# Zero rows written from DRAM during mamba, router logits as fp32r products, and rows turned between the down products

## The chip, the cores and the metric

One core of a Trainium2 chip runs the whole program in one launch. The metric is the device time of one execution in microseconds, as the median of several. An engine of the core is named as in the profile: PE (TensorE), DVE (VectorE), ACT (ScalarE), POOL (GpSimd) and SP (SyncE, which only issues transfers here).

## The reference

Two layers, each a mixer and a feed-forward part, over 4 sequences of 512 rows of 512 numbers. The change lies in the first layer's feed-forward part (a mixture of 32 experts) and touches the first lines of the mixer before it (mamba).

```python
x = x + _L0_attn_ref(_layernorm(x), ...)        # mamba
x = x + _L0_ffn_ref(_layernorm(x), ...)         # router, shared part, experts
x = x + _L1_attn_ref(_layernorm(x), ...)        # attention
x = x + _L1_ffn_ref(_layernorm(x), ...)         # low-rank experts

# _L0_ffn_ref
scores = softmax(x2d @ wg_router.T)             # 32 logits for each row
topk_w, topk_idx = top_k(scores, 6)
pos = cumsum(one_hot(topk_idx)) - 1             # place of each pair within its expert, capacity 768
xe = zeros((E, C, D)).at[flat_idx, safe_pos].add(x_rep)
ye = (silu(xe @ w_gate) * (xe @ w_up)) @ w_down # by expert
y = sum over the 6 of ye[flat_idx, safe_pos] * topk_w
sh = (silu(x2d @ ws_gate) * (x2d @ ws_up)) @ ws_down   # the shared part
return y + sh
```

## The kernel before

The program is a row of stages, `mamba`, `router`, `experts` (twice), `attention` and `low_rank`, with a barrier of all engines between them. Within a stage each engine runs its own instructions in the order in which they are written, and semaphores order the engines against each other; nothing is scheduled by a planner. Transfers that SP issues stand in one queue, in order of issue.

In `router` the residual `xs` stays on chip. A sequence is 4 tiles of 128 rows. `norm` (DVE) makes the normalised rows `r_xn`; SP stores them to the DRAM tensor `xn_rows`, from which the experts gather (L678); `r_xn` has one buffer, so `norm` of the next sequence waits for that store (`xn_stored`) before it writes. `turn` (PE, L894) transposes the rows into PSUM, two banks in turn; ACT makes `r_x_hi` of them (fp32r) and DVE what is left of them, `r_x_lo`. A product in this kernel is three fp32r products: high with high, high with low, low with high. The logits are an exception: `score` (L904) multiplies `r_x_hi` and `r_x_lo`, read as fp32, with the fp32 weights `r_w_r`, 32 products of 32 columns for a sequence, which the profile shows as two PE passes each.

The order on PE for a sequence: gate and up products in 6 tiles `m` (L931 to L933, called gates below), with `places` (L913, L914) ahead of m = 2; then `turn` of the next sequence; then the wait for `h_lo`; four down products of 18 matmuls (L945 to L947); then `score` of the next sequence. On DVE: `choose` (softmax, the six largest, one-hot), `r_h` and `r_h_lo` for each `m`, between them `place` and `norm` of the next sequence, then `rows_low` of the next sequence, and the sums of the down products into `xs`. POOL writes the pairs (row, weight) to the DRAM tensor `slots` by indirect transfers, 24 for a sequence.

The experts read `slots` and `expert_rows` in places that no row was sent to, so zeros must stand there first. At the start of `router` DVE clears two tiles, and SP writes them out: `slots` (L670), the last rows of `expert_rows` (L672), and for each expert two blocks of 128 rows (L674).

Before the first sequence ACT and DVE split the three shared weights into high and low parts (`r_w_hi` L739, `r_w_lo` L874); PE waits for all of them ahead of the first gate.

Of the kernel before, what the change touches and what calls it, by code (L numbers as in the profile page):

```python
# [13 lines left out]
F32 = mybir.dt.float32  # L14
# [69 lines left out]

def mamba(nc, io, xs, cst, tbl, zi):

    with ExitStack() as ctx:
# [43 lines left out]

        cst_ld, tbl_ld, small_ld = sem("cst_ld"), sem("tbl_ld"), sem("small_ld")
        x0_ld, x_ld, dt_ld, z_ld = sem("x0_ld"), sem("x_ld"), sem("dt_ld"), sem("z_ld")
# [447 lines left out]
def router(nc, io, xs, cst, tbl, zi, gslot, most, scattered, dr):  # L583

    with ExitStack() as ctx:
# [12 lines left out]
        w_lo = [sb(f"w_lo{j}", m, F32R) for j, m in enumerate(([P, KD, FS], [P, KD, FS], [P, MS, D]))]  # L598
        zero = sb("zero", [P, 2 * SLOTS // P], U32)
        zrow = sb("zrow", [P, D])  # L600
        st6 = sb("st6", [P, TPS, 6])
# [33 lines left out]
        raw_ld = [sem(f"raw_ld{j}") for j in range(3)]  # L635
        w_ld, prep, zeroed, cleared = sem("w_ld"), sem("prep"), sem("zeroed"), sem("cleared")
        step, pstep = sem("step"), sem("pstep")
# [20 lines left out]
        @block.sync  # L658
        def _(eng):
            eng.dma_start(w_r[:, :, :], io["w_r"].rearrange("(k p) n -> p k n", p=P)).then_inc(w_ld, 16)  # L660
            for j, n in enumerate(("ws_gate", "ws_up")):
                eng.dma_start(raw[j][:, :, :], io[n].rearrange("(k p) n -> p k n", p=P)).then_inc(raw_ld[j], 16)
            whole = FS // P

            eng.wait_ge(prep, 6)
# [15 lines left out]
            eng.wait_ge(cleared, 16 * (CAP // P - COMMON + 1))  # L681

        @block.gpsimd
        def _(eng):
            eng.wait_ge(zeroed, 16)
            with eng.Fori(0, SEQS) as b:
# [12 lines left out]
        def _(eng):  # L699
# [18 lines left out]
            def sequence(b, last):  # L718
# [26 lines left out]
        def _(eng):  # L745
            eng.memset(zero[:, :], 0).then_inc(prep, 1)
            eng.memset(zrow[:, :], 0.0).then_inc(prep, 1)
            eng.memset(raw[2][:, MS - 1, :], 0.0).then_inc(prep, 1)
            eng.memset(C[:, :, :], 0.0).then_inc(prep, 1)
            eng.memset(gslot[:, TILES:, :], 0).then_inc(prep, 1)  # L750
            eng.tensor_copy(tokf[:, :], tok0).then_inc(prep, 1)
            eng.wait_ge(prep, 6)

# [15 lines left out]

            def rows_low(b):  # L770
                for t in range(TPS):
                    eng.wait_ge(x_hi_ready, b * TPS + t + 1)
                    eng.tensor_tensor(x_lo[:, :, chunk(t)], ps[:, t % 2, :].rearrange("p (k n) -> p k n", k=KD),
                                      x_hi[:, :, chunk(t)].bitcast(F32), ALU.subtract).then_inc(x_lo_ready, 1)

# [16 lines left out]
            def choose(b, chain):  # L792

                lg = ps[:, 2, 0:TPS * EXPERTS].rearrange("p (t e) -> p t e", e=EXPERTS)
# [3 lines left out]
                eng.tensor_tensor(pr[:, :, :], lg, spread(mx[:, 0, :].unsqueeze(2), wide), ALU.subtract)\  # L798
                   .then_inc(lg_ready, 1)
# [28 lines left out]
            def place(b, chain):  # L828

                eng.wait_ge(pos_ps, b + 1)  # L830
                chain.done(eng.tensor_copy(C[:, 0, :], C[:, TPS, :]))
                pos = ps[:, 2, P:P + TPS * EXPERTS].rearrange("p (t e) -> p t e", e=EXPERTS)
                chain.done(eng.tensor_tensor(ohp[:, :, :].rearrange("p (t k) e -> p t k e", k=TOP_K),
# [14 lines left out]
            def sequence(b, last):  # L848
# [21 lines left out]
            norm(0, chain)  # L870
            rows_low(0)
            for j in range(3):
# [14 lines left out]
        def _(eng):  # L887
            def turn(b):
                for t in range(TPS):
                    eng.wait_ge(xn_ready, b * TPS + t + 1)  # L890
                    if t >= 2:
                        eng.wait_ge(x_lo_ready, b * TPS + t - 1)
                    for k in range(KD):
                        mm = eng.transpose(ps[:, t % 2, chunk(k)], xn[:, t, chunk(k)], ident)  # L894
                    mm.then_inc(xT_ps, 1)

            def score(b):
                eng.wait_ge(x_lo_ready, b * TPS + TPS)

                eng.wait_ge(slots_ready, b)  # L900
                for t in range(TPS):
                    for k in range(KD):
                        for x in (x_hi, x_lo):
                            mm = eng.matmul(ps[:, 2, t * EXPERTS:(t + 1) * EXPERTS], x[:, k, chunk(t)].bitcast(F32),  # L904
                                            w_r[:, k, :], start=(k == 0 and x is x_hi), stop=(k == KD - 1 and x is x_lo))
                mm.then_inc(lg_ps, 1)

            def places(b):

                eng.wait_ge(m_ready, b + 1)  # L910
                for t in range(TPS):
                    out = ps[:, 2, P + t * EXPERTS:P + (t + 1) * EXPERTS]
                    eng.matmul(out, before, M[:, t, :], start=True, stop=False)  # L913
# [3 lines left out]
            def sequence(b, last):  # L917
# [34 lines left out]

            eng.wait_ge(w_ld, 16)
            turn(0)
            score(0)
# [1251 lines left out]
def program(nc, io):  # L2207
    with ExitStack() as ctx:
# [11 lines left out]
              "slots": nc.dram_tensor("slots", (SLOTS + SEQ * TOP_K, 2), U32).ap()}  # L2220
        mamba(nc, io, xs, cst, tbl, zi)
        router(nc, io, xs, cst, tbl, zi, gslot, most, scattered, dr)
# [58 lines left out]
```

## Time and profile before

| | us |
|---|---|
| median of 3 runs | 3145.69 (3142.33 to 3149.5) |
| the profiled execution | 3143.35 |
| its span, first to last instruction | 3141.6 |
| PE busy | 2848.4 (91%) |
| DVE busy | 1585.4 (50%) |
| ACT busy | 1178.8 (38%) |
| POOL busy | 713.7 (23%) |
| mean granted TensorE clock | 0.944 |

The profile covers one execution. Busy times are of instructions, without waits; PE busy at a granted clock of 0.5 is PE at 1.2 instead of 2.4 GHz. A share over the whole span says little of one stage, so the stages are looked at by themselves.

### The profile page before, as it was taken

What the parts mean: (1) busy time and instruction counts of PE and PEld (TensorE: products, weight loads), DVE (VectorE), ACT (ScalarE), POOL (GpSimd) and SP (SyncE); (2) the same over time, 40 slices, a digit from 0 to 9 for tenths busy, and PEclk for the clock granted to TensorE, in tenths of its full rate; (3) what the DMA queues carried; (4) which work ended last, traced back from release to release, by engine and by line L of the source; (5) the groups of instructions that cost most, each with busy time, mean ns of one, the idle gap of its engine ahead of it and who ended that gap; (6) DMA issues with size and microseconds to landing.
All of it is one profiled execution on the core that took longest, in us unless ns stands there. A gap on an engine that the chain in (4) does not pass through costs nothing. (4 is left out here: it accounts for less than half of the span.)

```text
span 3141.6 us, 40828 instructions
## 1 busy us (share of the span) xinstructions
PE 2848.4 (91%) x14418; PEld 2226.2 (71%) x14418; DVE 1585.4 (50%) x2955; ACT 1178.8 (38%) x2352; POOL 713.7 (23%) x687
## 2 busy tenths in 40 slices
PE   7989899898599979999999999559999999999798
PEld 3655546555477769999999999447777777777554
DVE  5555656645433334444444444136666656666432
ACT  3223222222212124444444444225555555555311
POOL 0422304223213321111111111245133133111000
PEclk9989989898698989999999999779999999999899
DMA  4000000000800046565565655467346255230000
GB/s 154 1 1 1 1 0 0 1 1 0 294 23 14 1 155 209 180 213 185 197 200 179 206 176 198 120 172 156 107 126 157 95 135 148 89 114 28 28 27 27
DMA packets 190751, 322.94 MB, mean 103 GB/s; under 512 B 33248, under 2 KB 83296, under 8 KB 190624
## 3 DMA queue, kind: packets, MB, share of 16 engines
q1 hardware_dynamic: 145056, 228.89, 22.1%
q0 software_dynamic: 27136, 58.84, 8.5%
q10 hardware_dynamic: 18432, 33.56, 2.8%
q8 instruction: 74, 1.21, 0.2%
q14 instruction: 53, 0.43, 0.0%
HBM read 240.99 MB, written 80.25 MB: 102 GB/s over the span
## 5 line engine op out<-in xcount | busy, mean ns | idle before, releaser
L1268 PE MATMUL e_ps<-e_w_hi,e_x_hi 128*128 128x352 f32 x1024 | 354.5, 346 | 0.0
L1270 PE MATMUL e_ps<-e_w_hi,e_x_lo 128*128 128x352 f32 x1024 | 332.6, 325 | 0.0
L1269 PE MATMUL e_ps<-e_w_lo,e_x_hi 128*128 128x352 f32 x1024 | 330.6, 323 | 0.0
L1599 ACT ACTIVATE t_pr<-t_ps,t_nb,t_rs 128x128 f32<-128x128 f32 (+3 forms) x256 | 156.8, 616 | 262.9 <-DVE t_nb L1709 262.5
L1138 ACT ACTIVATE e_x_hi<-e_ps 128x512 fp32r<-128x512 f32 x128 | 76.4, 597 | 321.6 <-PE e_ps L1261 321.6
L1269 PEld LDWEIGHTS e_ps<-e_w_lo,e_x_hi 128*128 128x128 f32 x1024 | 193.7, 189 | 0.0
L1268 PEld LDWEIGHTS e_ps<-e_w_hi,e_x_hi 128*128 128x128 f32 x1024 | 193.6, 189 | 0.0
L1270 PEld LDWEIGHTS e_ps<-e_w_hi,e_x_lo 128*128 128x128 f32 x1024 | 192.1, 188 | 0.0
L1843 PE MATMUL t_ps<-t_w_hi,t_x_hi 128*128 128x512 f32 (+1 forms) x512 | 181.6, 355 | 6.9 <-ACT t_qr L1564 5.3
L1903 PE MATMUL t_ps<-t_kT,t_qT 128*128 128x512 f32 (+3 forms) x512 | 177.3, 445 | 2.9 <-issue 2.9
L493 PE MATMUL a_ps<-a_xnT,a_w_in 128*128 128x512 f32 x384 | 173.9, 616 | 0.0
L1845 PE MATMUL t_ps<-t_w_hi,t_x_lo 128*128 128x512 f32 (+1 forms) x512 | 172.9, 338 | 0.0
L1844 PE MATMUL t_ps<-t_w_lo,t_x_hi 128*128 128x512 f32 (+1 forms) x512 | 172.5, 337 | 0.0
L1215 DVE TENSOR_TENSOR e_h_lo<-e_ps,e_h_hi 128x384 fp32r<-128x384 f32 x128 | 71.3, 557 | 191.3 <-ACT e_h_hi L1158 191.3
L1210 DVE TENSOR_TENSOR e_x_lo<-e_ps,e_x_hi 128x512 fp32r<-128x512 f32 x128 | 88.4, 691 | 156.2 <-ACT e_x_hi L1138 156.2
L1480 POOL DMA_INDIRECT xs<-expert_rows,t_gsp x96 | 150.8, 1570 | 31.3 <-issue 20.3
L1268 PE MATMUL e_ps<-e_w_hi,e_h_hi 128*128 128x512 f32 x384 | 151.8, 395 | 2.0 <-DVE e_h_lo L1215 2.0
L1270 PE MATMUL e_ps<-e_w_hi,e_h_lo 128*128 128x512 f32 x384 | 153.3, 399 | 0.0
L1269 PE MATMUL e_ps<-e_w_lo,e_h_hi 128*128 128x512 f32 x384 | 151.8, 395 | 0.0
L493 PEld LDWEIGHTS a_ps<-a_xnT,a_w_in 128*128 128x128 f32 x384 | 75.9, 199 | 94.9 <-issue 94.9
L1729 DVE TENSOR_TENSOR t_pT_lo<-t_ps,t_pT_hi 128x512 fp32r<-128x512 f32 (+1 forms) x176 | 112.2, 637 | 52.0 <-ACT t_pT_hi L1609 51.6
L1110 POOL DMA_INDIRECT e_xg<-xn_rows,e_idxp x128 | 122.5, 957 | 41.2 <-issue 29.6
(298 smaller groups left out, 6696.2 us busy)
## 6 DMA issues: line engine op xcount, KB each, us to landing
expert_rows<-e_yo ACTq DMA_DIRECT2D x128, 256.0 KB, 4.0
t_w_hi<-att_hi SPq DMA_DIRECT2D x32, 1024.0 KB, 6.3
t_w_lo<-att_lo SPq DMA_DIRECT2D x32, 1024.0 KB, 8.8
e_raw_g<-in_w_gate SPq DMA_DIRECT2D x32, 704.0 KB, 4.4
e_raw_u<-in_w_up SPq DMA_DIRECT2D x32, 704.0 KB
expert_rows<-r_zrow SPq DMA_DIRECT2D x2, 8192.0 KB, 43.8
e_raw_d<-in_w_down SPq DMA_DIRECT2D x32, 512.0 KB, 4.2
e_a_raw<-in_w_att SPq DMA_DIRECT2D x16, 640.0 KB, 9.2
```

Of the source, the lines that this page charges most:

```text
L493: mm = eng.matmul(ps[:, 2 + m % 4, :], w_in[:, k, c0:c0 + P], xnT[:, k, :], start=(k == 0), stop=(k == KD - 1))
L1110: eng.indirect_dma_start(xg[:, q, c, :], None, dr["xn"], bass.IndirectOffsetOnAxis(ap=idxp[:, q, c:c + 1], axis=0))\
L1268: eng.matmul(out, hi, w_hi[w][:, q, k, :], start=(k == 0), stop=False)
L1269: eng.matmul(out, hi, w_lo[w][:, q, k, :], start=False, stop=False)
L1270: mm = eng.matmul(out, lo, w_hi[w][:, q, k, :], start=False, stop=(k == ks - 1))
L1480: eng.indirect_dma_start(xs[:, b * TPS + t, :], None, dr["ye"], bass.IndirectOffsetOnAxis(ap=gsp[:, b * TPS + t, k:k + 1], axis=0), comput ...
L1599: ins = eng.activation(pr[:, (g * NU + u) % PRS, k * w:(k + 1) * w], ps[:, (g * NU + u) % 2, k * w:(k + 1) * w], ACT.Exp, bias=nb[:, c:c + 1],
L1729: eng.tensor_tensor(pT_lo[at].rearrange("p j h n -> p h j n"), ps[:, 2 + (g * NU + u) % 2, 0:nh * (i + 1) * P].rearrange("p (h j n) -> p h ...
L1843: eng.matmul(out, xh, wh, start=(k == 0), stop=False)
L1844: eng.matmul(out, xh, wl, start=False, stop=False)
L1845: mm = eng.matmul(out, xl, wh, start=False, stop=(k == ks - 1))
L1903: eng.matmul(ps[:, bank, k * w:(k + 1) * w], qT[:, par, h, chunk(i)], kT[:, par, 0:w], start=True, stop=False)
```

## The change

Three edits. The zero rows are written by DMA from a new DRAM input of zeros, issued by SP in `mamba` behind mamba's own loads; SP waits for them at the end of `mamba`, and the two zero tiles of `router` are gone. The router's weights are split once into high and low parts side by side (`w_rr`, 64 columns), and a logit is the sum of two halves: `x_hi` times both parts in one fp32r product of 64 columns, `x_lo` times the high part in one of 32; DVE adds the halves in `choose`. And `turn` and `rows_low` of the next sequence are cut into tiles that stand between the down products.

```diff
-def mamba(nc, io, xs, cst, tbl, zi):
+def mamba(nc, io, xs, cst, tbl, zi, dr):
...
             eng.dma_start(tbl[:, :], io["numbers"]).then_inc(tbl_ld, 16)
+
+            eng.dma_start(dr["slots"][0:SLOTS, :].rearrange("(e n) o -> e (n o)", e=EXPERTS),
+                          spread(io["zeros"].bitcast(U32)[0:1, 0:2 * CAP], [EXPERTS, 2 * CAP])).then_inc(cleared, 16)
+            eng.dma_start(dr["ye"][SLOTS:, :].rearrange("(o p) d -> o (p d)", o=1), io["zeros"]).then_inc(cleared, 16)
+            for c in range(COMMON, CAP // P):
+                eng.dma_start(dr["ye"][0:SLOTS, :].rearrange("(e c p) d -> c e (p d)", c=CAP // P, p=P)[c],
+                              spread(io["zeros"], [EXPERTS, P * D])).then_inc(cleared, 16)
             eng.wait_ge(tbl_ld, 16)
+            eng.wait_ge(cleared, 16 * (CAP // P - COMMON + 2))
...
-            eng.dma_start(dr["slots"][0:SLOTS, :].rearrange("(p n) o -> p (n o)", p=P), zero[:, :]).then_inc(zeroed, 16)
-
-            eng.dma_start(dr["ye"][SLOTS:, :], zrow[:, :]).then_inc(cleared, 16)
-            for c in range(COMMON, CAP // P):
-                eng.dma_start(dr["ye"][0:SLOTS, :].rearrange("(e c p) d -> c p e d", c=CAP // P, p=P)[c],
-                              spread(zrow[:, :].unsqueeze(1), [P, EXPERTS, D])).then_inc(cleared, 16)
...
+            eng.wait_ge(w_ld, 16)
+            eng.activation(w_rr[:, :, 0:EXPERTS], w_r[:, :, :], ACT.Copy).then_inc(wr_hi, 1)
             root(0)
             rows_high(0)
...
-            eng.memset(zero[:, :], 0).then_inc(prep, 1)
-            eng.memset(zrow[:, :], 0.0).then_inc(prep, 1)
...
-                chain.done(eng.tensor_reduce(mx[:, 0, :], lg, AX_X, ALU.max))
+                chain.done(eng.tensor_copy(lg[:, :, :], parts[:, :, 0, :]))
+                chain.done(eng.tensor_tensor(lg[:, :, :], lg[:, :, :], parts[:, :, 1, :], ALU.add))
+                chain.done(eng.tensor_reduce(mx[:, 0, :], lg[:, :, :], AX_X, ALU.max))
...
-                if not last:
-                    rows_low(b + 1)
-                for t in range(TPS):
+                for t in range(TPS):
+                    if not last:
+                        for r in ((0, 1), (2,), (3,), ())[t]:
+                            rows_low(b + 1, r)
                     eng.wait_ge(o_ps, b * TPS + t + 1)
...
+            eng.wait_ge(wr_hi, 1)
+            eng.tensor_tensor(w_rr[:, :, EXPERTS:], w_r[:, :, :], w_rr[:, :, 0:EXPERTS].bitcast(F32), ALU.subtract)\
+               .then_inc(wr_lo, 1)
...
                     for k in range(KD):
-                        for x in (x_hi, x_lo):
-                            mm = eng.matmul(ps[:, 2, t * EXPERTS:(t + 1) * EXPERTS], x[:, k, chunk(t)].bitcast(F32),
-                                            w_r[:, k, :], start=(k == 0 and x is x_hi), stop=(k == KD - 1 and x is x_lo))
+                        eng.matmul(ps[:, 2, at:at + 2 * EXPERTS], x_hi[:, k, chunk(t)], w_rr[:, k, :], start=(k == 0), stop=False)
+                        mm = eng.matmul(ps[:, 2, at:at + EXPERTS], x_lo[:, k, chunk(t)], w_rr[:, k, 0:EXPERTS],
+                                        start=False, stop=(k == KD - 1))
...
-                if not last:
-                    turn(b + 1)
-                eng.wait_ge(h_lo_ready, b * MS + MS)
-                for t in range(TPS):
+                for t in range(TPS):
+                    if not last:
+                        for r in ((0, 1), (2,), (3,), ())[t]:
+                            turn(b + 1, r)
+                    if t == 0:
+                        eng.wait_ge(h_lo_ready, b * MS + MS)
                     if t >= 2:
                         eng.wait_ge(x_upd, b * TPS + t - 1)
```

SP's queue in mamba before, from the last weight on (DMA rows are transfers, out<-in, with partitions or rows and sizes; a branch ends the block):

```order
L197 DMA a_w_out<-in_w_out 128x8x512
L198 DMA xs<-in_u 128x12x512
L199 DMA tbl<-in_numbers 128x60
L579 UNCONDITIONAL_BRANCH
L658 UNCONDITIONAL_BRANCH
L660 DMA r_w_r<-in_w_r 128x4x32
```

And in the changed kernel:

```order
L197 DMA a_w_out<-in_w_out 128x8x512
L198 DMA xs<-in_u 128x12x512
L199 DMA tbl<-in_numbers 128x60
L201 DMA slots<-in_zeros 32x1536
L203 DMA expert_rows<-in_zeros 16x4096
L205 DMA expert_rows<-in_zeros 32x4x16384 x2
L587 UNCONDITIONAL_BRANCH
L666 UNCONDITIONAL_BRANCH
L668 DMA r_w_r<-in_w_r 128x4x32
```

The four fills stand ahead of the end of mamba's block, behind all loads that mamba itself waits for.

PE between the gates and the second down product, within the loop over sequences (L894 is the turn, L945 to L947 down), before:

```order
L933 MATMUL r_ps<-r_x_hi,r_w_lo 64x512
L890 ISA
L894 MATMUL r_ps<-cst,r_xn 128x128 x4
L890 REGISTER_ALU
L894 MATMUL r_ps<-cst,r_xn 128x128 x4
L890 REGISTER_ALU
L894 MATMUL r_ps<-cst,r_xn 128x128 x4
L890 REGISTER_ALU
L894 MATMUL r_ps<-cst,r_xn 128x128 x4
L938 REGISTER_ALU
L945 MATMUL r_ps<-r_w_hi,r_h_hi 128x512
```

The changed kernel at the same place (the turn is L899, down L953 to L955):

```order
L939 MATMUL r_ps<-r_x_hi,r_w_lo 64x512
L895 ISA
L899 MATMUL r_ps<-cst,r_xn 128x128 x4
L895 REGISTER_ALU
L899 MATMUL r_ps<-cst,r_xn 128x128 x4
L947 REGISTER_ALU
L953 MATMUL r_ps<-r_w_hi,r_h_hi 128x512
...
L955 MATMUL r_ps<-r_w_hi,r_h_lo 128x512
L895 REGISTER_ALU
L899 MATMUL r_ps<-cst,r_xn 128x128 x4
L953 MATMUL r_ps<-r_w_hi,r_h_hi 128x512
```

Two of the four tiles stay ahead of the first down product, the third stands behind it, and the fourth behind the second.

## Rows read from the trace of the kernel before

**Rows 1.** Windows: us, busy PE, PEld, DVE, ACT, POOL, clock, DMA share, GB/s.

```profile
36.00:785.00 749.00, 658.49 (x2885) 420.11 (x2883) 438.08 (x504) 214.85 (x346) 222.64 (x112) 0.92 0.00 0
791.00:1117.00 326.00, 286.72 (x1250) 226.88 (x1250) 124.93 (x313) 63.85 (x89) 96.23 (x104) 0.85 0.23 80
```

**Rows 2.** What PE waited for in the router: us in total, times, longest.

```profile
PE r_ps L931 <- DVE r_h L781: 20.1, 3, 19.2
```

**Rows 3.** Timeline of DVE, 840 to 863: start, us, what; idle before in brackets.

```profile
860.05 1.97 DVE L767 TENSOR_SCALAR r_xn<-xs,r_mv,r_sd 128x512 f32 x4 [19.30 <-DMA xn_rows<-r_xn]
```

**Rows 4.** Timeline of the SP queue, 788 to 870.

```profile
797.97 23.26 SPq L674 DMA_DIRECT2D expert_rows<-r_zrow  x2
821.60 40.96 SPq L678 DMA_DIRECT2D xn_rows<-r_xn  x2
```

**Rows 5.** Windows: fill; gates after the wait; three turnovers; last gates; 256-column fp32r.

```profile
820.00:843.00 23.00, 23.00 (x106) 18.83 (x105) 13.32 (x44) 5.60 (x8) 5.22 (x6) 0.97 1.05 405
862.67:875.31 12.64, 12.64 (x48) 8.88 (x49) 3.13 (x5) 1.73 (x3) 4.55 (x5) 0.88 0.24 83
899.77:923.03 23.26, 23.26 (x113) 20.69 (x113) 8.26 (x32) 2.19 (x3) 0.00 (x0) 0.78 0.00 1
972.09:996.92 24.83, 24.83 (x113) 22.05 (x113) 8.26 (x32) 2.19 (x3) 0.00 (x0) 0.73 0.00 0
1046.36:1069.62 23.26, 23.26 (x114) 20.67 (x114) 8.26 (x32) 2.19 (x3) 0.00 (x0) 0.78 0.00 0
1071.32:1093.78 22.46, 22.46 (x98) 16.68 (x97) 7.67 (x19) 3.35 (x6) 14.12 (x15) 1.00 0.02 1
2081.09:2082.85 1.76, 1.76 (x17) 1.76 (x16) 0.30 (x2) 0.70 (x4) 0.00 (x0) 1.00 0.04 9
```

**Rows 6.** Timeline of PE at the second sequence's logits.

```profile
900.01 0.39 PE L904 MATMUL r_ps<-r_w_r,r_x_lo 128*128 128x32 f32 x2
900.24 0.39 PE L904 MATMUL r_ps<-r_w_r,r_x_hi 128*128 128x32 f32 x2
```

**Rows 7.** Timeline of the router's start, all engines.

```profile
791.52 0.38 DVE L746 MEMSET r_zero<- 128x384 uint32 x1 [6.24 <-PEq L78]
...
792.50 0.48 DVE L748 MEMSET r_raw<- 128x512 f32 x1
...
803.49 0.63 PE L904 MATMUL r_ps<-r_w_r,r_x_hi 128*128 128x32 f32 x2 [1.41 <-DVE r_x_lo L773]
...
805.18 9.36 DVE L874 TENSOR_TENSOR r_w_lo<-r_raw,r_w_hi 128x2816 fp32r<-128x2816 f32 x3 [1.75 <-ACT r_w_hi L739]
...
808.02 2.76 ACT L739 ACTIVATE r_w_hi<-r_raw 128x3072 fp32r<-128x3072 f32 x1 [0.43 <-DMA r_raw<-in_ws_down]
...
817.16 0.77 PE L931 MATMUL r_ps<-r_x_hi,r_w_hi 128*128 128x512 f32 x1
```

**Rows 8.** Windows of the last stage: score to the second hidden product, three turnovers.

```profile
3018.17:3030.30 12.13, 12.13 (x49) 7.15 (x48) 4.14 (x24) 0.23 (x1) 0.00 (x0) 0.86 0.23 86
3057.90:3071.69 13.79, 13.79 (x49) 8.37 (x48) 4.14 (x24) 0.23 (x1) 0.00 (x0) 0.75 0.20 76
3099.29:3109.73 10.44, 10.44 (x50) 6.57 (x48) 4.15 (x24) 0.23 (x1) 0.00 (x0) 1.00 0.27 100
```

**Rows 9.** Windows: gates' end to logits, first and last of three; last sequence's down.

```profile
875.31:899.77 24.46, 21.87 (x90) 15.71 (x88) 6.61 (x10) 5.18 (x8) 0.00 (x0) 0.93 0.00 1
...
1021.79:1046.36 24.57, 21.98 (x89) 15.75 (x87) 6.61 (x10) 5.18 (x8) 9.28 (x11) 0.93 0.01 1
1096.71:1116.66 19.95, 19.95 (x72) 14.02 (x72) 2.06 (x3) 0.00 (x0) 7.84 (x10) 0.91 0.02 1
```

**Rows 10.** Timeline of PE at the last sequence's first down product.

```profile
1096.71 0.51 PE L945 MATMUL r_ps<-r_w_hi,r_h_hi 128*128 128x512 f32 x1 [2.77 <-DVE r_h_lo L787]
```

**Rows 11.** Timeline of PE in the experts: four transposes between products.

```profile
1502.86 0.60 PE L1261 MATMUL e_ps<-cst,e_xg 128*128 128x128 f32 x4
1503.22 0.41 PE L1268 MATMUL e_ps<-e_w_hi,e_x_hi 128*128 128x352 f32 x1
```

More of the change, by code:

```diff
@@ L132, in mamba @@
         ps = ctx.enter_context(nc.psum_tensor("a_ps", [P, 8, 512], F32))
-        cst_ld, tbl_ld, small_ld = sem("cst_ld"), sem("tbl_ld"), sem("small_ld")
+        cst_ld, tbl_ld, small_ld, cleared = sem("cst_ld"), sem("tbl_ld"), sem("small_ld"), sem("cleared")
         x0_ld, x_ld, dt_ld, z_ld = sem("x0_ld"), sem("x_ld"), sem("dt_ld"), sem("z_ld")
@@ L598, in router @@
         w_lo = [sb(f"w_lo{j}", m, F32R) for j, m in enumerate(([P, KD, FS], [P, KD, FS], [P, MS, D]))]
-        zero = sb("zero", [P, 2 * SLOTS // P], U32)
-        zrow = sb("zrow", [P, D])
+        w_rr = sb("w_rr", [P, KD, 2 * EXPERTS], F32R)
+        lg = sb("lg", [P, TPS, EXPERTS])
         st6 = sb("st6", [P, TPS, 6])
@@ L635, in router @@
         raw_ld = [sem(f"raw_ld{j}") for j in range(3)]
-        w_ld, prep, zeroed, cleared = sem("w_ld"), sem("prep"), sem("zeroed"), sem("cleared")
+        w_ld, prep, wr_hi, wr_lo = sem("w_ld"), sem("prep"), sem("wr_hi"), sem("wr_lo")
         step, pstep = sem("step"), sem("pstep")
@@ L663, in _ @@
             whole = FS // P
-            eng.wait_ge(prep, 6)
+            eng.wait_ge(prep, 4)
             eng.dma_start(raw[2][:, 0:whole, :], io["ws_down"][0:whole * P, :].rearrange("(k p) n -> p k n", p=P))\
@@ L680, in _ @@
             eng.wait_ge(xn_stored, 16 * SEQS)
-            eng.wait_ge(cleared, 16 * (CAP // P - COMMON + 1))
         @block.gpsimd
         def _(eng):
-            eng.wait_ge(zeroed, 16)
             with eng.Fori(0, SEQS) as b:
@@ L751, in _ @@
             eng.tensor_copy(tokf[:, :], tok0).then_inc(prep, 1)
-            eng.wait_ge(prep, 6)
+            eng.wait_ge(prep, 4)
             def norm(b, chain):
@@ L768, in norm, with rows_low @@
                                       ALU.subtract, ALU.mult).then_inc(xn_ready, 1)
-            def rows_low(b):
-                for t in range(TPS):
-                    eng.wait_ge(x_hi_ready, b * TPS + t + 1)
-                    eng.tensor_tensor(x_lo[:, :, chunk(t)], ps[:, t % 2, :].rearrange("p (k n) -> p k n", k=KD),
-                                      x_hi[:, :, chunk(t)].bitcast(F32), ALU.subtract).then_inc(x_lo_ready, 1)
+            def rows_low(b, t):
+                eng.wait_ge(x_hi_ready, b * TPS + t + 1)
+                eng.tensor_tensor(x_lo[:, :, chunk(t)], ps[:, t % 2, :].rearrange("p (k n) -> p k n", k=KD),
+                                  x_hi[:, :, chunk(t)].bitcast(F32), ALU.subtract).then_inc(x_lo_ready, 1)
             def hidden(b, m):
@@ L792, in choose @@
             def choose(b, chain):
-                lg = ps[:, 2, 0:TPS * EXPERTS].rearrange("p (t e) -> p t e", e=EXPERTS)
+                parts = ps[:, 2, 0:TPS * 2 * EXPERTS].rearrange("p (t j e) -> p t j e", j=2, e=EXPERTS)
                 wide = [P, TPS, EXPERTS]
                 eng.wait_ge(lg_ps, b + 1)
-                chain.done(eng.tensor_reduce(mx[:, 0, :], lg, AX_X, ALU.max))
-                eng.tensor_tensor(pr[:, :, :], lg, spread(mx[:, 0, :].unsqueeze(2), wide), ALU.subtract)\
+                chain.done(eng.tensor_copy(lg[:, :, :], parts[:, :, 0, :]))
+                chain.done(eng.tensor_tensor(lg[:, :, :], lg[:, :, :], parts[:, :, 1, :], ALU.add))
+                chain.done(eng.tensor_reduce(mx[:, 0, :], lg[:, :, :], AX_X, ALU.max))
+                eng.tensor_tensor(pr[:, :, :], lg[:, :, :], spread(mx[:, 0, :].unsqueeze(2), wide), ALU.subtract)\
                    .then_inc(lg_ready, 1)
@@ L831, in place @@
                 chain.done(eng.tensor_copy(C[:, 0, :], C[:, TPS, :]))
-                pos = ps[:, 2, P:P + TPS * EXPERTS].rearrange("p (t e) -> p t e", e=EXPERTS)
+                pos = ps[:, 2, 2 * P:2 * P + TPS * EXPERTS].rearrange("p (t e) -> p t e", e=EXPERTS)
                 chain.done(eng.tensor_tensor(ohp[:, :, :].rearrange("p (t k) e -> p t k e", k=TOP_K),
@@ L870, in _ @@
             norm(0, chain)
-            rows_low(0)
+            eng.wait_ge(wr_hi, 1)
+            eng.tensor_tensor(w_rr[:, :, EXPERTS:], w_r[:, :, :], w_rr[:, :, 0:EXPERTS].bitcast(F32), ALU.subtract)\
+               .then_inc(wr_lo, 1)
+            for t in range(TPS):
+                rows_low(0, t)
             for j in range(3):
@@ L887, in _, with turn @@
         def _(eng):
-            def turn(b):
-                for t in range(TPS):
[L890 to L895, printed above, removed]
+            def turn(b, t):
+                eng.wait_ge(xn_ready, b * TPS + t + 1)
+                if t >= 2:
+                    eng.wait_ge(x_lo_ready, b * TPS + t - 1)
+                for k in range(KD):
+                    mm = eng.transpose(ps[:, t % 2, chunk(k)], xn[:, t, chunk(k)], ident)
+                mm.then_inc(xT_ps, 1)
             def score(b):
@@ L901, in score @@
                 for t in range(TPS):
+                    at = 2 * t * EXPERTS
                     for k in range(KD):
-                        for x in (x_hi, x_lo):
-                            mm = eng.matmul(ps[:, 2, t * EXPERTS:(t + 1) * EXPERTS], x[:, k, chunk(t)].bitcast(F32),
-                                            w_r[:, k, :], start=(k == 0 and x is x_hi), stop=(k == KD - 1 and x is x_lo))
+                        eng.matmul(ps[:, 2, at:at + 2 * EXPERTS], x_hi[:, k, chunk(t)], w_rr[:, k, :], start=(k == 0), stop=False)
+                        mm = eng.matmul(ps[:, 2, at:at + EXPERTS], x_lo[:, k, chunk(t)], w_rr[:, k, 0:EXPERTS],
+                                        start=False, stop=(k == KD - 1))
                 mm.then_inc(lg_ps, 1)
@@ L911, in places @@
                 for t in range(TPS):
-                    out = ps[:, 2, P + t * EXPERTS:P + (t + 1) * EXPERTS]
+                    out = ps[:, 2, 2 * P + t * EXPERTS:2 * P + (t + 1) * EXPERTS]
                     eng.matmul(out, before, M[:, t, :], start=True, stop=False)
@@ L951, in sequence @@
                     score(b + 1)
-            eng.wait_ge(w_ld, 16)
-            turn(0)
+            for t in range(TPS):
+                turn(0, t)
+            eng.wait_ge(wr_lo, 1)
             score(0)
@@ L2220, in program @@
               "slots": nc.dram_tensor("slots", (SLOTS + SEQ * TOP_K, 2), U32).ap()}
-        mamba(nc, io, xs, cst, tbl, zi)
+        mamba(nc, io, xs, cst, tbl, zi, dr)
         router(nc, io, xs, cst, tbl, zi, gslot, most, scattered, dr)
@@ L2255 @@
         "u": a["L0_attn_u"].reshape(SEQS * SEQ, D),
-        "consts": constants(), "numbers": numbers(),
+        "consts": constants(), "zeros": np.zeros((1, P * D), np.float32), "numbers": numbers(),
         "w_in": a["L0_attn_W_in"].T, "w_out": a["L0_attn_W_out"].T,
```

## Prediction

> **What bounds the kernel now.** I read the busy shares by stage first [rows 1]: in the router stage (791 to 1117 us) PE is busy for 286.7 of 326 us at a mean granted clock of 0.85, so what PE waits for, and at which of its two levels (1.2 and 2.4 GHz) it runs, is what the stage costs. Every other engine has slack there. The stages behind it start at a barrier, so a shorter router moves all of them forward by as much.
>
> Then PE's waits in that stage [rows 2]. One wait of 19.2 us stands out: the gate products L931 for `r_h`. The timeline of VectorE shows why [rows 3]: `r_xn` of the next sequence (L767) waited 19.30 us for the landing of `xn_rows<-r_xn`, and the product `r_h` that PE needs stands behind it. The SP queue shows why that store was late [rows 4]: the two fills of `expert_rows` held the queue for 23.26 us, and the stores behind them for 40.96 us more. Each writes 32 experts x 128 rows x 2 KB = 8192 KB.
>
> Then the three turnovers between sequences: last down product, logits (L904), first gates. Windows cut from the first logit pass to the first pass of `places` (L913) last 23.26, 24.83 and 23.26 us at a mean clock of 0.78, 0.73 and 0.78 [rows 5]. The 96 gate passes of the last sequence ran wholly at 2.4 GHz and took 22.46 us, so the 48 in such a window are worth 11.23 us. A logit pass starts 0.112 us after the one before it (two passes in 0.22 us, 900.01 to 900.24) [rows 6]; 64 of them are 7.17 us. Time lost to the clock is length x (1 - clock): 23.26 x 0.22 = 5.1 us. 11.23 + 7.17 + 5.1 = 23.5, so the account closes to 0.3 us.
>
> **Term 1: the fills move into mamba: 20.2 us.** All 17.2 MB (2 x 8192 KB, 256 KB and 192 KB) leave the router's SP queue. The store of `xn` is then issued when `r_xn` is written, about 798, behind only the weight loads, the last of which lands at 808.02 [rows 7]; it is needed at 840.8, so it has over 25 us to spare. What is late next is VectorE's own chain place, norm, `r_h`: PE's other two waits there share 20.1 - 19.2 = 0.9 us [rows 2], so 0.5 us remains of the 19.2: 18.7 gained. PE also came back from that wait at 1.2 GHz: 12.64 us at a clock of 0.88 [rows 5] are 1.5 us lost, gained too. Bounds 18.5 to 20.7.
>
> In mamba the fill is hidden by 749 us in which DMA is at 0.00 [rows 1]; SP has nothing else there, and mamba's own loads are ahead of the fills. PE kept its pace beside a fill: all the time busy from 820 to 843, with DMA at 405 GB/s and a clock of 0.97 [rows 5]. One semaphore more to clear costs nothing that counts.
>
> **Term 2: logits in the three turnovers: 21.8 us.** 64 fp32 passes (two for each product) become 32 fp32r products of 64 and 32 columns. No fp32r product under 256 columns is in the trace. Those of 256 columns start every 1.76 / 15 = 0.117 us [rows 5], and fp32 passes of 32 columns every 0.112 us: neither the columns nor the type moved it, so I take 0.112 us, 3.58 us for 32. The clock: the last stage (low_rank) has a score of 32 short passes in the same place, and its three turnovers, from the first of these to the second tile's hidden product, lost 12.13 x 0.14 = 1.7, 13.79 x 0.25 = 3.4 and 0 us [rows 8]. Mean 1.7. A turnover is then 3.58 + 11.23 + 1.7 = 16.5 us, three are 49.6 against 71.35 now. Bounds: no clock lost 26.9 us gained, 3.4 lost each time 16.6.
>
> The Trainium skill ("TensorE: Matmul & The Clock Gate", Back-to-back issue gap) gives about 81 ns for each pair of weight load and matmul of 128 columns in a stream. By it 32 products would take 2.6 us, and the three turnovers would gain 3 us more. No row here goes below the 0.112 us, so the sum keeps that.
>
> VectorE gets two more operations on 128x128 ahead of the maximum (copy of one half, add of the other), about 0.3 us each. PE's gates of m = 0 and 1 (11.2 us) hide them, since `r_h` of m = 1 waits for ACT anyway; exposed they would cost 4 x 0.6 = 2.4 us. `w_rr` is made by one ACT and one VectorE operation while the first rows are turned; PE's new wait for it has only the first logits behind it.
>
> **Term 3: rows turned between the down products: 3.6 us.** Now a boundary lasts from the end of the gates to the first logit 24.46 us in the first of three and 24.57 in the last, 24.4 in the mean [rows 9]: PE turns two row tiles, waits for `r_x_lo`, turns two more, and only then starts down. After the change down waits for `r_h_lo` alone. The last sequence, which has no rows to turn, shows that wait: its gates ended at 1093.78 and down began at 1096.71 [rows 5, 10], so 2.93 us, which cover the first two tiles. Its down took 19.95 us at a clock of 0.91: 18.15 at full clock [rows 9]. The other eight transposes, four at a time between products: four cost 0.36 us in the experts (1502.86 to 1503.22) and slow the next product a little [rows 11]; 0.9 us for both. VectorE's `r_x_lo` of tiles 2 and 3 now stand behind its waits for down products of some 4.5 us each; PE needs them only at the logits, one and two products later. 2.93 + 18.15 + 0.9 = 22.0, plus clock lost on the short wait: 1.8 us in that last sequence, 0 if the granted clock holds; I take 1.2. 23.2 against 24.4: 1.2 us each. Bounds 1.9 (1.8 lost every time) to 7.3.
>
> On the clock, rows first: four transposes in the experts' stream ran at 2.4 GHz [rows 11]. The Trainium skill ("TensorE: Matmul & The Clock Gate", PE-mode transpose) says that transposes do not count as busy for the clock gate. By it the eight would run at half the pace as well, 1.8 instead of 0.9 us, and term 3 would shrink to 0.9 us. The row shows that a busy stream around them is enough, so the sum does not use it.
>
> **Term 4: the start of the router: 3.2 us.** Two memsets fewer put everything 0.98 us earlier (792.50 - 791.52) [rows 7]. The first logits (803.49 to 817.16, all at 1.2 GHz) now set the start of the gates. Halved to 6.8 us they end near 809.3, and the split of the weights is late next: VectorE's three `r_w_lo` ended at 805.18 + 9.36 = 814.54; 0.98 earlier that is 813.6, or 814.1 if the third waits for `r_w_hi` as loaded now (808.02 + 2.76 + 3.3). From 817.16 to about 813.9. PE starts the gates at 1.2 GHz as it does now. Bounds 2.5 to 3.8.
>
> **Sum.** 20.2 + 21.8 + 3.6 + 3.2 = 48.8 us; bounds 39.5 to 58.7. The profiled execution took 3143.35 us (span 3141.6), so it would take 3094.6. The median of the three runs shown is 2.3 us above it: 3097, from 3087 to 3106.
>
> **Rivals.**
> *The fill is not done when mamba is (slower).* SP waits for it ahead of the barrier. 17.2 MB in 749 us need 23 GB/s; at 21.5 GB/s it ends 50 us late and eats the whole gain, and below that the kernel is slower: at 20 GB/s by some 64 us (3210). For it: a copy from DRAM to DRAM in which 16 engines read the same 256 KB is in no row. Against it: 405 GB/s in the fill now [rows 5], seventeen times what is needed. Chance 0.04.
> *The fill disturbs mamba.* Code is loaded by DMA too, and a late block would stop an engine, 5 to 25 us in all: 3102 to 3122. Against it: router and fill shared the DMA engines from 798 on, and PE waited for nothing but the rows above. Chance 0.08.
> *Narrow fp32r products cost double*, as fp32 ones do by their two passes: term 2 falls away, term 4 is 1.0. 48.8 - 21.8 - 2.2 = 24.8 gained: 3121. For it: no narrow one has been seen. Chance 0.05.
> *The store stays late*, behind something else in the queue: term 1 falls away, 3117. Only 4.3 MB of loads are ahead of it. Chance 0.03.
>
> **How the numbers follow.** The sum holds with 0.80, its own range 3087 to 3106. The range 3086 to 3110 leaves out the last two rivals, the first and half of the second, and some 0.03 of the sum's tails: 0.19. A change under 0.2% (6.3 us) is what a measurement of this kernel cannot tell from none. Faster 0.94, the same 0.02, slower 0.04.
>
> **What would show it.** Right: no wait of `r_xn` for `xn_rows`, and gates of the first sequence unbroken but for half a microsecond; DMA busy early in mamba and quiet long before its end; 32 logit products at 0.11 us, turnovers near 16.5 us; down begins 2.9 us behind the gates; the first gate near 814 waits for `r_w_lo`. Wrong: a gap at the end of mamba with SP waiting for `a_cleared`; logit products at 0.22 us at full clock; or 3.4 us lost to the clock in every turnover, which would put the time at 3102.

## The result and the profile after

| | before | changed |
|---|---|---|
| median of four executions, us | 3144.01 (3138.92 to 3149.50) | 3095.91 (3087.75 to 3098.13) |
| ratio, 95% interval | | 0.9844 [0.9827, 0.9861] |
| profiled execution and its span, us | 3143.35, 3141.6 | 3098.13, 3096.3 |
| mamba's last matmul starts at | 783.96 | 789.84 |
| router's last product starts at | 1116.66 | 1072.08 |
| between these two | 332.70 | 282.24 |

The kernel is 48 us faster. In the two profiles the router is 50.5 us shorter, where the prediction's sum was 48.8; mamba ended 5.9 us later, which nothing in the sum foresaw, and the stages behind the router took 0.7 us less: 50.5 - 5.9 + 0.7 = 45.3, the difference of the spans. Two things are to be explained: whether the router's 50.5 us are made up as predicted, and whether the fills cost mamba those 5.9.

The SP queue of the changed kernel, behind mamba's loads (start, us, what):

```profile
28.04 0.66 SPq L201 DMA_DIRECT2D slots<-in_zeros  x1
28.74 0.61 SPq L203 DMA_DIRECT2D expert_rows<-in_zeros  x1
29.39 1.26 SPq L205 DMA_DIRECT2D expert_rows<-in_zeros  x2
...
803.96 171.18 SPq L680 DMA_DIRECT2D xn_rows<-r_xn  x4
```

The two large fills hold the queue for 1.26 us; before, 23.26 [rows 4]. The store of the first sequence's rows goes out at 803.96, at once; its row spans all four stores of the stage, and each of them took SP about 0.4 us. The row of stores in [rows 4] has to be read the same way: its 40.96 us, which the prediction takes for time that the stores held the queue, run from the first store to the second. The first one alone took 20.69 us to issue, from 821.60 on. No term of the sum rests on that. What mamba and the router look like then (windows, columns as in [rows 1]), first the 60 us in which the fills move, then the rest of mamba:

```profile
30.00:90.00 60.00, 47.21 (x111) 21.89 (x110) 39.54 (x64) 22.58 (x39) 7.69 (x5) 0.83 0.93 319
90.00:780.00 690.00, 610.74 (x2770) 399.07 (x2768) 404.70 (x456) 194.35 (x311) 217.73 (x107) 0.92 0.00 0
```

DMA moves 319 GB/s for 60 us and is silent from there on. What PE waits for in the router now:

```profile
PE r_ps L899 <- DVE r_xn L767: 12.0, 1, 12.0
PE r_ps L953 <- DVE r_h_lo L786: 8.5, 4, 2.8
PE r_ps L937 <- DVE r_w_lo L880: 4.5, 1, 4.5
PE r_ps L909 <- issue: 1.5, 1, 1.5
PE r_ps L899 <- DVE r_x_lo L772: 0.7, 1, 0.7
```

The 20.1 us of gates for `r_h` [rows 2] are gone, and VectorE writes the next `r_xn` without a bracket behind it, where it had 19.30 us of `xn_rows` [rows 3]:

```profile
843.54 2.07 DVE L767 TENSOR_SCALAR r_xn<-xs,r_mv,r_sd 128x512 f32 x4
```

Windows of the stretches that the terms speak of: the first sequence's gates from m = 2 (before: 832.03 to 875.31, 43.28 us); the three boundaries, from the end of the gates to the first logit [rows 9]; the three turnovers, from the first logit to the first pass of `places` [rows 5]:

```profile
834.68:857.54 22.86, 22.72 (x99) 16.74 (x98) 12.77 (x33) 6.12 (x9) 14.36 (x15) 1.00 0.14 47
857.54:881.20 23.66, 21.76 (x90) 15.60 (x88) 6.61 (x10) 5.18 (x8) 10.25 (x12) 0.93 0.02 2
922.03:945.69 23.66, 21.76 (x90) 15.61 (x88) 6.61 (x10) 5.18 (x8) 10.30 (x11) 0.93 0.01 1
986.54:1010.18 23.64, 21.74 (x89) 15.59 (x87) 6.61 (x10) 5.18 (x8) 10.27 (x11) 0.93 0.01 1
881.20:897.61 16.41, 16.41 (x81) 13.84 (x81) 8.86 (x34) 2.19 (x3) 0.00 (x0) 0.90 0.00 0
945.69:962.12 16.43, 16.43 (x82) 13.81 (x81) 8.86 (x34) 2.19 (x3) 0.00 (x0) 0.90 0.00 0
1010.18:1025.06 14.88, 14.88 (x81) 12.71 (x81) 8.76 (x34) 2.19 (x3) 0.00 (x0) 1.00 0.00 1
```

The last column but two is the clock: the boundaries lose 23.66 x 0.07 = 1.7 us each, the turnovers 1.6, 1.6 and 0. Such a loss is one low spell, a stretch of a few us in which PE's granted clock is at 1.2 GHz. Two turnovers of the same work with a spell and without one differ by 1.55 us (16.43 and 14.88), so length x (1 - clock) puts the price somewhat high. The timeline of PE shows the narrow fp32r products 0.11 us apart, at 64 columns as at 32:

```profile
881.33 0.26 PE L910 MATMUL r_ps<-r_w_rr,r_x_lo 128*128 128x32 f32 x1
881.44 0.28 PE L909 MATMUL r_ps<-r_w_rr,r_x_hi 128*128 128x64 f32 x1
881.55 0.26 PE L910 MATMUL r_ps<-r_w_rr,r_x_lo 128*128 128x32 f32 x1
```

and the first gate waits for the split weights, as in the prediction's fourth term (before, with no wait, at 817.16 [rows 7]):

```profile
819.95 0.79 PE L937 MATMUL r_ps<-r_x_hi,r_w_hi 128*128 128x512 f32 x1 [4.47 <-DVE r_w_lo L880]
```

### The profile page after: what moved, and what is told of

Its sections match the earlier page's. It is cut to its first block and busy times, and to the rows that moved or that the text cites. A ratio compares the mean times of both kernels' runs of the same rounds, so it can differ in the third digit from the quotient of the medians.

```text
span 3096.3 us, 40580 instructions
## 1 busy us (share of the span) xinstructions
PE 2819.5 (91%) x14290; PEld 2195.3 (71%) x14290; DVE 1586.1 (51%) x2962; ACT 1179.0 (38%) x2353; POOL 715.0 (23%) x687
```

## The experiments

"Router" is the time from the start of mamba's last matmul to the start of the router's last product; it is free of what happens in mamba and behind. Medians are of five executions (before, changed and three products: four); the kernel before, run beside them, had 3142.28, 3142.47 and 3144.66 us in the three sets.

| kernel | median, us (range) | ratio to before, 95% | router, us | mamba's last matmul |
|---|---|---|---|---|
| before | 3144.01 | | 332.70 | 783.96 |
| changed | 3095.91 (3087.75 to 3098.13) | 0.9844 [0.9827, 0.9861] | 282.24 | 789.84 |
| changed, again | 3092.91 (3086.80 to 3097.32) | 0.9841 [0.9824, 0.9857] | 282.25 | 784.25 |
| fills alone | 3118.53 (3116.22 to 3125.52) | 0.9931 [0.9917, 0.9944] | 309.44 | 783.66 |
| logits undone | 3115.71 (3111.93 to 3122.09) | 0.9915 [0.9901, 0.9929] | 305.44 | 788.15 |
| turns undone | 3095.94 (3091.66 to 3096.98) | 0.9846 [0.9832, 0.9859] | 286.12 | 788.57 |
| fills later | 3089.63 (3087.59 to 3092.23) | 0.9831 [0.9818, 0.9845] | 282.24 | 784.24 |
| three products | 3099.02 (3097.74 to 3101.01) | 0.9864 [0.9849, 0.9879] | 292.39 | 782.26 |
| split wait | 3076.46 (3069.49 to 3080.05) | 0.9783 [0.9768, 0.9798] | 266.49 | 788.38 |
| split waits, start too | 3072.13 (3071.16 to 3081.74) | 0.9783 [0.9765, 0.9800] | 262.45 | 789.18 |
| scores between | 3071.91 (3065.31 to 3076.20) | 0.9769 [0.9747, 0.9791] | 260.97 | 787.99 |
| scores between, fills later | 3071.84 (3066.89 to 3076.62) | 0.9769 [0.9748, 0.9791] | 260.97 | 788.36 |

**Fills alone.** The kernel before with only the fills moved.

> The kernel before with the fills alone moved to mamba. Theory A (the fills cost mamba nothing, and the 5.9 us by which mamba ended later in the profile of the changed kernel are clock of that execution): term 1's 20.2 us and the 0.98 us of the two memsets, 3144.0 - 21.2 = 3122.8 us; mamba's last matmul ends about 784.4 us from the span's start as before. Theory B (the fill's 17 MB delay mamba's loads and shift its clock for the rest of the stage): 5.9 us of that are lost again, 3128.7 us, and the last matmul of mamba ends near 790. Both: no wait of the gate products for the rows behind the store of xn (19.2 us before).

The router fell by 23.3 us to 309.44, and mamba's last matmul stood at 783.66, where it was before. Its windows beside the same fill:

```profile
30.00:90.00 60.00, 49.34 (x130) 23.47 (x129) 38.59 (x61) 23.17 (x39) 7.69 (x5) 0.89 0.97 318
831.25:854.11 22.86, 22.71 (x98) 16.74 (x98) 12.78 (x33) 6.13 (x9) 14.37 (x15) 1.00 0.14 47
```

PE does 49.34 us of work in those 60 at 318 GB/s, and did 49.62 without a fill in the kernel before. Theory A holds here. The median is 4.3 us below its 3122.8: the router accounts for 2.1 of them (23.3 for 21.2), and the kernel before, run beside it, stood 1.7 lower than the 3144.0 of that sum.

**Logits undone.** The changed kernel with

```diff
-                        eng.matmul(ps[:, 2, at:at + 2 * EXPERTS], x_hi[:, k, chunk(t)], w_rr[:, k, :], ...)
-                        mm = eng.matmul(ps[:, 2, at:at + EXPERTS], x_lo[:, k, chunk(t)], w_rr[:, k, 0:EXPERTS], ...)
+                        for x in (x_hi, x_lo):
+                            mm = eng.matmul(ps[:, 2, t * EXPERTS:(t + 1) * EXPERTS], x[:, k, chunk(t)].bitcast(F32), w_r[:, k, :], ...)
```

> The changed kernel with the logits as fp32 products again (fills and turns as changed). Theory: term 2 as the trace of the changed kernel has it, three turnovers of 16.4, 16.4 and 14.9 us in place of 71.35 us together, so 23.6 us, and 2.2 us of term 4: 3095.9 + 25.8 = 3121.7 us. By the prediction's own terms (21.8 and 2.2) 3119.9 us. Rival (the shorter logits only hand time to a wait of the first gates on VectorE, which now has two operations more): under 15 us, 3111 us or less.

The router grew by 23.2 us. Between fills alone and turns undone, which differ in the logits too, it is 23.3. That is 2.6 us short of the theory's 25.8 and 0.8 short of the prediction's own 24.0: the three turnovers add up to 69.72 us and not to 71.35, and one boundary of this profile has no low spell. The rival's "under 15" is out.

**Turns undone.** All four turns ahead of the down products again.

> The changed kernel with all four turns ahead of the down products again, and the wait for h_lo behind them. Term 3 as predicted: 3.6 us, 3099.5 us. Term 3 as the trace of the changed kernel has it (each boundary 23.65 us, before 24.4): 2.2 us, 3098.1 us. Rival (the turns between the products cost clock and columns that the stall covered before): no difference, 3095.9 us or less.

The router grew by 3.9 us; between fills alone and logits undone, the other pair that differs in this, by 4.0. The windows of the three boundaries and the three turnovers say where they are:

```profile
856.28:880.70 24.42, 21.83 (x90) 15.90 (x88) 6.62 (x10) 5.18 (x8) 10.31 (x12) 0.93 0.02 1
921.55:945.85 24.30, 21.70 (x89) 15.83 (x88) 6.62 (x10) 5.18 (x8) 10.30 (x11) 0.93 0.01 0
988.27:1012.80 24.53, 21.93 (x90) 15.61 (x88) 6.52 (x10) 5.18 (x8) 10.30 (x11) 0.93 0.01 0
880.70:897.14 16.44, 16.44 (x81) 13.96 (x81) 8.85 (x34) 2.19 (x3) 0.00 (x0) 0.90 0.00 0
945.85:963.85 18.00, 18.00 (x81) 15.22 (x81) 8.85 (x34) 2.19 (x3) 0.00 (x0) 0.81 0.00 0
1012.80:1029.21 16.41, 16.41 (x81) 13.79 (x81) 8.76 (x34) 2.19 (x3) 0.00 (x0) 0.90 0.01 1
```

The boundaries are 0.76, 0.64 and 0.89 us longer than in the changed kernel, 2.3 together. The rest is clock: 3.1 us more in the turnovers (18.00 and 16.41 us at 0.81 and 0.90, where the changed kernel's had 16.43 at 0.90 and 14.88 at 1.00), and 1.5 less in the last down products (18.4 us, 19.9 in the changed kernel). Such spells move between executions (below). By the median the turns can't be told from nothing: 3095.94 against 3093.36 over the nine executions of the changed kernel.

**Fills later, and the changed kernel again.** In the first, SP waits for the first sequence's sums before it issues the fills (they went out at 271.79 us, not at 200 as expected). The second has no edit.

```diff
             eng.wait_ge(tbl_ld, 16)
+            eng.wait_ge(x_upd, TPS)
             eng.dma_start(dr["slots"][0:SLOTS, :]...
```

> The changed kernel with the fills issued only when the first sequence of mamba is through (SyncE waits for its four additions to xs, about 200 us into the span) in place of right behind the loads. Theory B (the fills right behind the loads make mamba later): w_out lands 16.2 us after its issue again in place of 17.7, ScalarE's first dt operation starts near 27.9 us in place of 29.3, and mamba gets back what it lost, up to 5.9 us: 3090 us. Theory A (clock of that execution alone): 3096 us, mamba's end as likely at 784 as at 790.

> The changed kernel itself once more, unedited, for its mamba. Theory A (the late end of mamba, 789.8 us, belongs to that one execution, whose first load of rows landed after 25.9 us in place of 22.9 before any fill was issued): executions differ among themselves, the median falls between 3089.6 us (fills later) and 3095.9 us, and mamba's last matmul may start anywhere from 783.5 to 790 us. Theory B (the fills behind the loads cost mamba time): median 3095.9 us again, above the 3089.6 us of the fills issued later by more than the scatter, and mamba ends at 788 us or later. Both: the router takes 282.2 us from mamba's last matmul to its own last one.

The changed kernel in a second profile: the window of the fills, then from the timeline the last sum of mamba and the end of the router:

```profile
30.00:90.00 60.00, 49.85 (x130) 23.54 (x129) 38.33 (x60) 23.14 (x39) 7.69 (x5) 0.89 0.94 318
```

```profile
784.88 0.69 DVE L345 TENSOR_TENSOR xs<-xs,a_ps 128x512 f32<-128x512 f32 x1 [12.72 <-PE a_ps L465]
1066.50 0.41 PE L972 MATMUL r_ps<-r_C,cst 128*128 128x32 f32 x2
```

The same program, fills included, ended mamba at 784.88 here and at 790.47 in the first profile, where the row of that sum is

```profile
790.47 0.69 DVE L345 TENSOR_TENSOR xs<-xs,a_ps 128x512 f32<-128x512 f32 x1 [12.74 <-PE a_ps L465]
```

So the 5.9 us belong to an execution, as theory A has it. The clock in the 60 us from 30 on is 0.83 in the first profile and 0.89 in the second, and the load of the rows took longer in the first. Its issue in the first profile and in the second (KB, us to landing):

```profile
xs<-in_u SPq DMA_DIRECT2D x1, 3072.0 KB, 25.9
```

```profile
xs<-in_u SPq DMA_DIRECT2D x1, 3072.0 KB, 22.8
```

That isn't the fills either, which stand behind the same load in both, and not the whole of it: in scores between the load took 22.9 us, and mamba's last matmul still started at 787.99. At the third of mamba's sums into `xs` the first profile is 2.0 us behind (192.94 against 190.92); at the fourth it is 4.9. Windows of the 24 matmuls before the fourth sum, first and second profile:

```profile
264.93:275.94 11.01, 10.84 (x24) 5.34 (x24) 0.01 (x1) 1.62 (x3) 4.04 (x4) 0.73 0.00 0
```

```profile
262.82:271.00 8.18, 8.02 (x24) 3.77 (x24) 0.00 (x1) 1.52 (x3) 4.04 (x4) 1.00 0.01 2
```

The same work took 2.8 us longer at the lower clock, long after the fills had landed. All twelve profiles are of one of these two kinds: the seven whose third sum started at 191.19 us or later have this low spell, the five with 190.96 or earlier do not.

By medians fills later was 3.7 us below the nine executions of the changed kernel, which alone would have left theory B standing; a second pair that differs in this alone settled it:

> The same kernel with the fills issued when mamba's first sequence is through, the second pair of kernels that differ in this alone. Theory A (the fills behind the loads cost mamba nothing): the time of its partner within 2 us. Theory B (they cost it the 3 to 4 us by which the medians of the first pair differ, 3089.6 us against 3093.4 over nine executions): 3 to 4 us below its partner.

3071.84 against 3071.91 us, and mamba's last matmul at 788.36 against 787.99. With the fills later the low spell came all the same: the clock was 0.66 from 262 to 272, the fourth sum started at 274.49, and the first fill was issued only at 275.26. The fills behind the loads cost mamba nothing that these runs can tell. Why a shift of a few tenths of a us at the third sum goes with a spell of 2.8 us stays open.

**Three products.** Is it the type or the place side by side that made the logits short?

```diff
-                        eng.matmul(ps[:, 2, at:at + 2 * EXPERTS], x_hi[:, k, chunk(t)], w_rr[:, k, :], start=(k == 0), stop=False)
+                        eng.matmul(ps[:, 2, at:at + EXPERTS], x_hi[:, k, chunk(t)], w_rr[:, k, 0:EXPERTS], ...)
...
+                    for k in range(KD):
+                        mm = eng.matmul(ps[:, 2, at + EXPERTS:at + 2 * EXPERTS], x_hi[:, k, chunk(t)], w_rr[:, k, EXPERTS:], ...)
```

> The changed kernel with the high rows multiplied by the high weights and by the low weights in two products of 32 columns in place of one of 64: 48 products a score in place of 32, as many columns in all. Theory (a narrow fp32r product costs the same 0.11 us whatever its width, so side by side saves a third): a score takes 5.4 us in place of 3.6, three turnovers lose 1.8 us each, 5.4 us in the router's 282.2. Rival (columns set the cost): a score stays at 3.6 us and the time is that of the changed kernel.

Its turnovers (windows), and two of its products (timeline):

```profile
873.58:893.40 19.82, 19.82 (x98) 17.23 (x98) 8.85 (x34) 2.19 (x3) 0.00 (x0) 0.83 0.00 0
941.45:961.26 19.81, 19.81 (x98) 17.10 (x98) 8.86 (x34) 2.19 (x3) 0.00 (x0) 0.83 0.00 0
1007.77:1029.18 21.41, 21.41 (x97) 18.58 (x97) 8.84 (x34) 2.19 (x3) 0.00 (x0) 0.76 0.00 1
```

```profile
874.05 0.26 PE L909 MATMUL r_ps<-r_w_rr,r_x_hi 128*128 128x32 f32 x1
874.16 0.26 PE L911 MATMUL r_ps<-r_w_rr,r_x_lo 128*128 128x32 f32 x1
```

A product of 32 columns takes the same 0.11 us as one of 64, so 16 more cost 1.8 us, as expected; but the turnovers grew by 3.4 us each against the changed kernel's second profile (16.43, 16.42 and 18.01), 10.2 in all. The clock is the other half: 0.83, 0.83 and 0.76 against 0.90, 0.90 and 0.81, one spell more in each. The theory had the price of a product right and the loss too small by that spell; the rival is out. The answer is both: the type takes 64 passes down to 48 products in a score, and the place side by side takes them down to 32.

**Split wait, and the start.** The largest wait left is that for `r_h_lo`, 8.5 us. Only the last two of the six row groups are late, and the products read them last.

```diff
-                    if t == 0:
-                        eng.wait_ge(h_lo_ready, b * MS + MS)
...
                     for m in range(MS):
+                        if t == 0 and m >= MS - 2:
+                            eng.wait_ge(h_lo_ready, b * MS + m + 1)
+                        if t == 0 and m == 0:
+                            eng.wait_ge(h_lo_ready, b * MS + MS - 2)
```

> The changed kernel with the wait for h_lo ahead of the down products split: the first token tile starts when four of the six row groups of h_lo are there, and waits for the fifth and sixth just ahead of their own products. Theory (the stall of 1.9 us in three boundaries and of 2.9 in the last one has only the late fifth and sixth group behind it, and a clock spell of 3.4 us follows it): the four stalls go, 8.6 us, and with them up to four spells at 1.7 us, 6.8 us: router 267 to 274 us in place of 282.2. Rival (the turn of the third row tile then waits for x_lo in place of h_lo): under 3 us.

The router took 15.8 us less, 0.5 below the 267 us at which the theory's range ends. PE's waits in it are those of the changed kernel without `r_h_lo`, and the three boundaries and the last down products run wholly at 2.4 GHz:

```profile
856.05:875.99 19.94, 19.94 (x90) 14.44 (x88) 6.61 (x10) 5.19 (x8) 10.26 (x12) 1.00 0.02 2
916.83:936.77 19.94, 19.94 (x89) 14.44 (x87) 6.61 (x10) 5.19 (x8) 10.28 (x11) 1.00 0.01 1
976.06:996.01 19.95, 19.95 (x90) 14.44 (x88) 6.60 (x10) 5.18 (x8) 10.28 (x11) 1.00 0.01 1
1036.59:1054.87 18.28, 18.28 (x74) 12.79 (x72) 4.03 (x6) 1.74 (x3) 10.18 (x12) 1.00 0.02 1
```

A boundary fell from 23.66 to 19.94 us. Of these 3.7 us the low spell is 1.55 (the one boundary without it in the changed kernel's second profile took 22.11), and the wait, with PE's start behind it, 2.2. The next kernel moves the waits for the split weights as well, from ahead of the loop to the products that read them (`w_lo_ready[j]` into the loop over j at m = 0, the third to the first down product).

> The kernel with the split wait, and besides each of the three waits for the low weights moved from ahead of the loop to the products that read them: the first gate products wait for the low gate weights alone, the up products for theirs, the first down products for theirs. Theory (the first gate at 30.1 us behind mamba's last matmul waits 4.5 us for the last of three subtractions that it does not read): 4.5 us more than the split wait, router 263 to 270 us. Rival (VectorE's choice of experts stays behind the three subtractions, so the places of the first sequence come late and take the wait over): nothing more than the split wait.

The router took 4.0 us less again, to 262.45, half a us under the theory's range: the first gate followed the logits at once, 25.5 us behind mamba's last matmul in place of 30.1, and the places took no wait over.

**Scores between.** Each tile's logits behind that tile's down products.

```diff
                     mm.then_inc(o_ps, 1)
-                if not last:
-                    score(b + 1)
+                    if not last:
+                        score(b + 1, (t,))
```

> The kernel with the split waits, and the next logits multiplied tile by tile behind each tile's down products in place of all at once behind the last. Theory (the clock falls behind a score of 3.5 us of narrow products: in four of the six turnovers of the two split-wait profiles a spell of 3.4 us at the low level begins behind the score's start): a score of 0.9 us among down products leaves no spell, up to 1.7 us in each turnover, router 258 to 262.5 us against 262.45. Rival (the first tiles wait for x_lo between the down products): a new wait of up to 1 us a tile, router 263 to 267 us.

The router took 1.5 us less, within the theory's range. One window over all three turnovers, from the first sequence's gates to the end of the router, ran at 1.00, and so did the same window with the fills later:

```profile
832.60:1048.96 216.36, 215.84 (x996) 164.00 (x994) 94.32 (x245) 48.99 (x75) 97.02 (x103) 1.00 0.05 15
```

Part of the gain was given back ahead of that window, where the places of the first sequence, now earlier than VectorE's choice of experts, waited:

```profile
PE r_ps L920 <- DVE r_tokf L828: 1.4, 1, 1.4
```

Behind that wait the clock was 0.69 from 828.00 to 830.00 and 0.58 from there to 832.60, ahead of the window above. This version has the shortest router and 0.9769 of the time before; by time it can't be told from the one with the two split waits.

## Why the prediction was right, and where it was not

| | predicted, us | measured, us |
|---|---|---|
| term 1, fills | 20.2 | 20.4 in its stretch (43.28 to 22.86) |
| term 2, logits | 21.8 | 23.6 and 20.5 in two profiles; 21.0 by undoing it |
| term 3, turns | 3.6 | 2.3 and 3.8 in the boundaries of two profiles; 3.9 by undoing it |
| term 4, start | 3.2 | 3.1 |
| in no term | 0 | 1.1 and 2.6 in two profiles |
| sum, router | 48.8 | 50.5 |

What is in no term is, in both profiles, the gates of the second and third sequence, from the first pass of `places` to the boundary: 24.88 and 24.87 us before, 24.4 each time in the changed kernel. In the second profile the last down products took 1.6 us less besides, for want of a low spell.

**Term 1** held in its stretch. Fills alone gained 22.4 us outside the start; the 2.0 beyond the stretch are mostly the last down products, 18.4 us there where the profile before had 19.95 at a clock of 0.91 [rows 9].

**Term 2** held: turnovers of 16.41, 16.43 and 14.88 us against 16.5 each, and 0.112 us a product. The clock lost in them was 1.6, 1.6 and 0, in the second profile 1.6, 1.6 and 3.4, the sizes that the prediction borrowed from the last stage [rows 8]. The 81 ns of the Trainium skill ("TensorE: Matmul & The Clock Gate", Back-to-back issue gap) were not reached here, at 64 or at 32 columns. By undoing it: 23.2 less the 2.2 that the start gained by it is 21.0. VectorE's two operations more stayed hidden: among PE's waits above, none is of the gates for `r_h`.

**Term 3** had the right mechanism, and its one weak step was the clock behind the short wait, "1.8 us in that last sequence, 0 if the granted clock holds; I take 1.2". That was a pick between two bounds, not worked out from rows. Without a spell a boundary took 22.10 or 22.11 us, where the prediction's terms ahead of the clock add up to 22.0; with one it took 23.63 to 23.66, so the spell is worth 1.55. It came in all three boundaries of the first profile, whose gain is 2.3, and in two of three in each of four other profiles with the same wait (the second profile, logits undone, fills later, three products): 11 of 15, which is 1.1 us in the mean. That the 1.2 lies near this is luck.

On transposes, with the stall gone, eight in a row (0.80 us) and twice four more lay in boundaries at a granted clock of 1.00. The Trainium skill says ("TensorE: Matmul & The Clock Gate", PE-mode transpose) that transposes do not count as busy for the clock gate; the eight at half the pace that the prediction worked out from it did not come. Whether transposes count as busy these runs do not tell, only that in a busy stream they cost no clock.

**Term 4** held: the first gate came 30.1 us behind mamba's last matmul in place of 33.2. Fills alone, with two memsets fewer, gave 0.9 of that, the logits the other 2.2, and the wait for `r_w_lo` was the next limit, as split waits show by removing it.

**The rivals.** The fill was done at about 90 us, not at mamba's end. It did not disturb mamba: the profiles with the fills early and late show the same two kinds of mamba. The prediction's 5 to 25 us for a late block of code are worked out from no row, and no run shows such a block. Narrow products did not cost double, and the store was not late.

**What the sum could not know.** It took mamba and the last stages from one execution. Mamba's end varied from 782.3 to 789.8 us over these profiles, and the changed kernel's executions from 3086.8 to 3098.1 us. That the median of the first four lay 1 us from the forecast is finer than this scatter, so it is luck; over nine it is 3093.36.

## What to carry to other kernels

A measured wait and a count of equal instructions carried the sum; what moved single terms by 1 to 3 us from one profile to the next was low spells of the clock. So price a short stall as the stall plus the low spell behind it, and count over several profiles how often that spell comes. Before waiting for a whole tensor, look at which part of it the first products read: splitting two such waits was worth 20 us of the router, nearly as much as the logits. And compare a stage by its own length in the profile: a gain of 4 us was clear in the router's length and invisible in medians that scatter by 10.

## What was not expected of the hardware

- 8192 KB written from one row of 256 KB of zeros in DRAM cost the queue 0.63 us (1.26 for two), where the same fill from a tile on chip in pieces of 2 KB had held it for 23.26 us for two [rows 4]. Whether the source or the larger pieces did it was not tested. PE's work beside it was 49.34 us in 60, without it 49.62.
- A stall of 1.9 us cost 3.7 where a low spell came behind it, in 11 of 15 boundaries; behind the longer stall of the last sequence, 2.8 us, one came in three of eight profiles. In the first profile the four stalls were 8.5 us, and their removal gave 15.8.
- In mamba a low spell of 2.8 us came in the seven profiles whose third sum into `xs` started at 191.19 us or later, and in none of the five where it started at 190.96 or earlier.
- Sixteen narrow products more in a score cost 3.4 us, of which their own length was 1.8; the rest was one more spell at the low clock.
